# Leaving GpSimd's drain out of the two block ends of an attention and mixture-of-experts kernel

## The chip, the cores and the metric

The kernel runs on one core of a Trainium2 chip. A core has a matrix engine (PE, with its weight loads PEld), a vector engine (DVE), a scalar engine (ACT), GpSimd (POOL) and SyncE (SP), which each run a list of instructions of their own and meet only through semaphores. The metric is the device time of one execution in microseconds, the median of several runs.

## What is computed

For 32 sequences of 256 tokens of width 256: cross attention with 16 heads against a context of the same length, then a feed-forward layer with a shared part and 8 experts, of which each token takes two.

```python
x = x + _L0_xattn_ref(ctx_2048, _layernorm(x, axis=-1), L0_xattn_b, itok_Bx1_68_817)
x = x + _L0_ffn_ref(_layernorm(x, axis=-1), ...)

def _L0_ffn_ref(x, sw1, sw2, sw3, ew1, ew2, ew3, rw, rb):
    shared = (silu(x @ sw1) * (x @ sw2)) @ sw3
    probs = jax.nn.softmax(jnp.einsum('btd,de->bte', x, rw) + rb, axis=-1)
    w, idx = jax.lax.top_k(probs, TOP_K)
    ...
    return shared + routed
```

## The kernel before

The program is two blocks, one after the other. In each, every engine has a list of its own (a function under `@block.sync`, `@block.gpsimd` and so on).

**Block 1** (`attention_phase`, opened on line 440, its end recorded under line 324) runs through the 32 sequences in a software pipeline: attention, second layer norm, routing logits, ranks, and the shared part for the first 28 sequences. From the fifth step on it also scatters the normalized rows of earlier sequences to the list of the expert that each token chose: SP loads the rows twice into `stages` (`load_stage`, line 272), Pool writes each token's gate beside it and issues 4 indirect DMAs for a sequence (`scatter`, line 294). Block 1 does this for 28 sequences, 14 pairs of them, so 112 DMAs. SP's list ends with waits for everything that the block has stored, those scatters among it (line 508). Pool's list ends with the rank of the last sequence (line 592).

**Block 2** (`expert_phase`, opened on line 1213, its end recorded under line 1159) first scatters the last four sequences (16 more DMAs of Pool). SP waits for these, then loads, run by run, the rows of one expert's tile (line 1229) and that expert's three weight matrices (line 86). There are 45 runs: 2 of the shared part, 28 routed ones of 512 tokens, and 15 of 256. In each, PE turns the rows (line 1343), multiplies with the gate and up weights (line 1360) and with the down weights (line 1380); ACT and DVE split the operands in two parts and apply the gating; ACT scales the result into `y_out` (line 1435); Pool takes the token numbers (lines 1291 and 1297) and adds 128 rows at a time to the output in memory with an indirect DMA (line 1304): 4 in a wide run, 2 in a narrow one, 150 in all. Pool's list ends with a wait until all 150 adds have landed.

A `PEq`, `POOLq` and so on in the profile is the engine's list, not its datapath. `hold` and `wait_for` (lines 74 and 67) are helpers that wait on a semaphore.

Of the kernel before, what the change touches and what calls it, by code (L numbers as in the profile page):

```python
# [297 lines left out]
def attention_phase(nc, sh, rt, x, ctx, itok, att_b, rw, rb, out, xn_dram, slots_dram, ident, first_rows, first_w, first_split):  # L298
# [25 lines left out]
    with ExitStack() as st:  # L324
# [112 lines left out]
            for b in range(B - 4, B + 1):  # L437
                single(b)

        block = st.enter_context(nc.Block())  # L440

        @block.sync
        def _(sp):
# [694 lines left out]
def expert_phase(nc, sh, rt, xn_dram, slots_dram, shared_w, routed_w, out, ident, rows0, w_raw0,  # L1138
# [20 lines left out]
    with ExitStack() as st:  # L1159
# [50 lines left out]
        up_done, silu_done, h_done, h_hi_ready, h_lo_ready = map(  # L1210
            sem, "up_done silu_done h_done h_hi_ready h_lo_ready".split())
        y_done, y_ready = sem("y_done"), sem("y_ready")
        block = st.enter_context(nc.Block())

        def added_by(n, part=None):
# [400 lines left out]
def build(nc, x, ctx, itok, att_b, sw1, sw2, sw3, ew1, ew2, ew3, rw, rb, out):  # L1617
    sh = Shape(x, ctx, ew1)
    flat = lambda a: a.rearrange("b s d -> (b s) d")
    rows = lambda n, r: nc.dram_tensor(n, [r, sh.ROW], F32).ap()  # L1620
    xn_dram, slots_dram = rows("xn_rows", sh.TOK), rows("slot_rows", sh.ROWS)
    shared_w, routed_w = (sw1, sw2, sw3), (ew1, ew2, ew3)
    with ExitStack() as st:
        sb = lambda n, s, d=F32: st.enter_context(nc.sbuf_tensor(n, s, d))
        sem = lambda n: st.enter_context(nc.semaphore(n))
        rt = Routing(nc, sh, st)
        ident = sb("ident", [P, P])

        rows0 = sb("rows0", [P, sh.TILE // P, sh.ROW])
        w_raw0 = sb("w_raw0", [P, 3 * sh.D * sh.HID // P])  # L1630
        rows_ld, w_ld = two_sems(sem, "rows_ld"), two_sems(sem, "w_ld")
        split0 = (sb("w_hi0", [P, 3 * sh.D * sh.HID // P], F32R), sb("w_lo0", [P, 3 * sh.D * sh.HID // P], F32R),
                  sem("w_hi_ready"), sem("w_lo_ready"), sem("w3_lo_ready"))
        attention_phase(nc, sh, rt, flat(x), flat(ctx), itok, att_b, rw, rb, out, xn_dram, slots_dram, ident,
                        (rows0, rows_ld[0]), (w_raw0, w_ld[0], shared_w), split0)
        expert_phase(nc, sh, rt, xn_dram, slots_dram, shared_w, routed_w, out, ident, rows0, w_raw0,
                     rows_ld, w_ld, split0)
# [21 lines left out]
```

How the kernel before makes its waits and increments, by code:

```python
def wait_for(eng, ready, value):  # L64
    if not isinstance(value, int) or value > 0:
        eng.wait_ge(ready, value)
# [2 lines left out]
def hold(eng, passed, ready, value):  # L70
    if not isinstance(value, int) or value > 0:
        eng.wait_ge(ready, value)
        eng.sem_inc(passed, 1)
# [75 lines left out]
    def setup_pool(self, pool):  # L150
        g, sh = self.nc.gpsimd, self.sh
        mask = self.stages[:, 0, 0, 0, 0:P]
        g.memset(self.minus_one[:], -1.0).then_inc(self.masks_ready, 1)
        g.memset(self.before_e[:], 0.0).then_inc(self.masks_zero, 1)
        g.memset(mask, 0.0).then_inc(self.masks_zero, 1)
        g.memset(self.ones[:].bitcast(F32), 1.0).then_inc(self.masks_ready, 1)
        pool.wait_ge(self.masks_zero, 2)
        g.affine_select(out=self.before_e[:], in_=self.before_e[:], compare_op=ALU.is_ge, fill=1.0, base=0,
                        pattern=[[-1, sh.E], [1, sh.E]], channel_multiplier=0).then_inc(self.masks_ready, 1)
        g.affine_select(out=mask, in_=mask, compare_op=ALU.is_ge, fill=1.0, base=0,
                        pattern=[[-1, P]], channel_multiplier=1).then_inc(self.masks_zero, 1)
        pool.wait_ge(self.masks_zero, 3)
        g.tensor_copy(self.before_k[:], mask).then_inc(self.masks_ready, 1)
        pool.wait_ge(self.masks_ready, 4)
# [1 line left out]
    def setup_dve(self, dve):  # L167
        v, sh = self.nc.vector, self.sh
        dve.wait_ge(self.iota_ready, 3)
        v.tensor_copy(self.expert[:], self.expert_i[:]).then_inc(self.state_ready, 1)
```

## Time and profile before

| | us |
|---|---|
| median of 3 runs | 1691.82 (1691.1 to 1692.29) |
| the profiled execution, device time | 1694.49 |
| its span, first to last instruction | 1692.4 |
| busy: PE, DVE, ACT, POOL | 1567.4, 1235.6, 972.6, 904.0 |

The span is cut into two parts by the barrier on line 324, at about 989.7 us. In both parts PE is the busiest engine. The page gives shares over the whole span; for single instructions of the barriers one has to ask for the lines 324 and 1159.

### The profile page before, as it was taken

Reading aid. Unit: us, or ns where it says so; the run is one execution under the profiler, and the core shown is the slowest. Engines: PE = TensorE matmul, PEld = TensorE weight load, DVE = VectorE, ACT = ScalarE, POOL = GpSimd, SP = SyncE. Lnnn points to the kernel's source line nnn. Section 1 sums busy time; section 2 is a strip of 40 time slices with the busy share of each in tenths; the row PEclk is TensorE's granted clock in tenths of the full one; section 3 lists DMA queues with packets and bytes.
Section 4 is the critical chain, followed back from the end, with each engine's and each line's share of the span. In section 5 each row is a group of like instructions: output and inputs, shape, how many; then the busy total and the mean of one; then the engine's idle time right before and its main releaser. Section 6 shows DMA issues by size and latency. Waiting matters only on the chain. (4 is left out here: it accounts for less than half of the span.)

```text
span 1692.4 us, 40708 instructions
## 1 busy us (share of the span) xinstructions
PE 1567.4 (93%) x12580; PEld 1305.0 (77%) x12580; DVE 1235.6 (73%) x2925; ACT 972.6 (57%) x1814; POOL 904.0 (53%) x1338
## 2 busy tenths in 40 slices
PE   5999999899999999989989758999999999999997
PEld 3777777777777777767777447888988888899997
DVE  6788888888888888888888754556565565656774
ACT  3765565555565555555556524555555555656774
POOL 6445666666576676666666444343443434435444
PEclk9999999999999999999999968999999999999999
DMA  5322323223232242332332446666666666657884
GB/s 213 120 76 84 125 83 125 98 91 128 81 127 91 82 136 87 115 103 81 125 100 90 138 141 192 157 148 141 164 142 156 142 141 164 145 141 175 216 225 77
DMA packets 164489, 218.56 MB, mean 129 GB/s; under 512 B 12492, under 2 KB 123596, under 8 KB 164428
## 3 DMA queue, kind: packets, MB, share of 16 engines
q1 hardware_dynamic: 136684, 181.20, 33.0%
q0 software_dynamic: 27744, 36.59, 12.8%
q8 instruction: 33, 0.54, 0.1%
q14 instruction: 28, 0.23, 0.0%
HBM read 141.09 MB, written 76.66 MB: 129 GB/s over the span
## 5 line engine op out<-in xcount | busy, mean ns | idle before, releaser
L1304 POOL DMA_INDIRECT out_rows<-y_out,idx x150 | 236.6, 1577 | 383.5 <-ACT y_out L1435 334.0
L659 DVE TENSOR_REDUCE negm<-s_ps 128x2 f32<-128x512 f32 x512 | 328.4, 682 | 25.8 <-PE s_ps L910 23.1
L846 ACT ACTIVATE prob<-st_ps 128x512 f32<-128x512 f32 x512 | 279.8, 603 | 39.2 <-PE st_ps L922 32.6
L858 ACT CAST k_rows<-tp 128x512 fp32r<-128x512 f32 x128 | 75.4, 589 | 190.4 <-PE tp L896 190.4
L1499 DVE TENSOR_TENSOR w_lo<-w_raw,w_hi 128x1024 fp32r<-128x1024 f32 x132 | 160.4, 1224 | 29.2 <-ACT w_hi L1424 29.2
L1380 PE MATMUL y<-w_hi,h_hi 128*128 128x256 f32 x600 | 172.1, 287 | 9.5 <-DVE h_lo L1511 9.5
L1380 PE MATMUL y<-w_hi,h_lo 128*128 128x256 f32 x600 | 170.3, 284 | 0.0
L1380 PE MATMUL y<-w_lo,h_hi 128*128 128x256 f32 x600 | 170.2, 284 | 0.0
L951 PE MATMUL ff<-fx_hi,w_hi 128*128 128x256 f32 x448 | 138.9, 310 | 31.1 <-DVE fh L683 31.1
L910 PE MATMUL s_ps<-k_rows,q_rows 64*128 64x256 f32 x1024 | 142.1, 328 | 24.3 <-DVE negm L659 21.4
L910 PEld LDWEIGHTS s_ps<-k_rows,q_rows 64*128 64x128 f32 x1024 | 87.8, 190 | 94.6 <-issue 54.4
L294 POOL DMA_INDIRECT slot_rows<-stages,idx_s x128 | 130.1, 1017 | 56.4 <-issue 29.7
L1444 ACT ACTIVATE act_g<-gate 128x512 f32<-128x512 f32 (+1 forms) x180 | 94.9, 527 | 112.5 <-PE up L1360 110.8
L1493 DVE TENSOR_TENSOR x_lo<-tp_e,x_hi 128x1024 fp32r<-128x1024 f32 (+1 forms) x45 | 47.0, 1045 | 151.7 <-ACT x_hi L1419 151.7
L1511 DVE TENSOR_TENSOR h_lo<-h_full,h_hi 128x512 fp32r<-128x512 f32 (+1 forms) x180 | 107.9, 600 | 50.2 <-ACT h_hi L1450 50.2
L936 PE MATMUL pv<-prob,v_and_one 128*32 128x256 f32 x2048 | 139.2, 390 | 1.2 <-ACT prob L846 1.2
L1450 ACT CAST h_hi<-h_full 128x512 fp32r<-128x512 f32 (+1 forms) x180 | 98.8, 549 | 72.0 <-DVE h_full L1507 71.8
L922 PE MATMUL st_ps<-qm_rows,k_rows 64*128 64x256 f32 x1024 | 135.9, 335 | 3.5 <-ACT prob L846 3.4
L1360 PE MATMUL gate<-x_hi,w_hi 128*128 128x512 f32 (+1 forms) x360 | 133.8, 372 | 3.7 <-DVE x_lo L1493 2.2
L1507 DVE TENSOR_TENSOR h_full<-act_g,up 128x512 f32<-128x512 f32 (+1 forms) x180 | 107.5, 597 | 40.5 <-ACT act_g L1444 39.8
L1424 ACT CAST w_hi<-w_raw 128x1024 fp32r<-128x1024 f32 x132 | 136.2, 1042 | 0.6 <-DMA w_raw<-in_L_ffn_ew 0.6
L951 PE MATMUL ff<-fx_hi,w_lo 128*128 128x256 f32 x448 | 129.2, 288 | 0.0
(211 smaller groups left out, 4390.6 us busy)
## 6 DMA issues: line engine op xcount, KB each, us to landing
w_raw<-in_L_ffn_ew SPq DMA_DIRECT2D x129, 512.0 KB, 4.9
slot_rows<-zeros SPq DMA_DIRECT2D x43, 516.0 KB, 9.5
stages<-xn_rows SPq DMA_DIRECT2D x64, 258.0 KB, 5.0
c_in<-in_ctx SPq DMA_DIRECT2D x32, 512.0 KB, 4.2
rows<-slot_rows SPq DMA_DIRECT2D x28, 516.0 KB, 4.3
xn_rows<-xn SPq DMA_DIRECT2D x32, 258.0 KB, 2.5
x_in<-in_x SPq DMA_DIRECT2D x32, 256.0 KB, 4.5
x_res<-in_x SPq DMA_DIRECT2D x32, 256.0 KB, 2.7
```

What stands on the lines that cost most here:

```text
L294: g.indirect_dma_start(xn_rows, bass.IndirectOffsetOnAxis(ap=self.idx[p][:, c, j:j + 1], axis=0), self.stages[:, p, c, j, :], None).then_i ...
L659: v.tensor_reduce(negm[:, j, mine], s_ps[:, a * HALF:(a + 1) * HALF].rearrange("p (h s) -> p h s", h=2), AX.X, ALU.max, negate=True).then_ ...
L846: a.activation(prob[:, s % 4, cols], st_ps[:, cols], ACT.Exp).then_inc(exp_done, 1)
L910: last = t.matmul(s_ps[:, c0:c0 + S], q_rows[half[hh], pair, j * P:j * P + P], k_rows[p][half[hh], pair, :], start=True, stop=True)
L922: last = t.matmul(st_ps[:, c0:c0 + S], k_rows[p][half[hh], u, kt * P:kt * P + P], qm_rows[half[hh], u, :], start=True, stop=True)
L936: last = t.matmul(pv[OW * r:OW * (r + 1), g % 2, :], v_cols[p][:, kt, h, :], prob[:, u % 4, c0:c0 + S], start=(kt == 0), stop=(kt == J - 1))
L951: last = t.matmul(ff[:, n, :], a[:, at:at + P], x_part[:, c, :], start=(k == 0), stop=(k == 5))
L1304: g.indirect_dma_start(out, bass.IndirectOffsetOnAxis(ap=idx[p][:, c:c + 1], axis=0), y_out[p][:, c, :], None, compute_op=ALU.add).then_in ...
L1360: last = t.matmul(bank[:, hc % 2, 0:w], a[:, at:at + P], b[:, c, 0:w], start=(k == 0), stop=(k == 3 * DC - 1))
L1380: last = t.matmul(y[:, k, c * D:(c + 1) * D], a[:, hc, tok:tok + P], b[:, at:at + D], start=(m == 0), stop=(m == 3 * HC - 1))
L1424: a.copy(w_hi[p][:, cols], w_raw[p][:, cols]).then_inc(w_hi_ready, 1)
L1499: v.tensor_tensor(w_lo[p][:, cols], w_raw[p][:, cols], w_hi[p][:, cols].bitcast(F32), ALU.subtract)\
```

## The change

Both blocks are opened with an argument that leaves Pool's drain out of their end.

```diff
@@ attention_phase
-        block = st.enter_context(nc.Block())
+        block = st.enter_context(nc.Block(no_gpsimd_drain=True))
@@ expert_phase
-        block = st.enter_context(nc.Block())
+        block = st.enter_context(nc.Block(no_gpsimd_drain=True))
```

## Rows read from the trace of the kernel before

**Rows 1.** The page's span; line, engine, operation, count, busy, idle; issues and landing.

```profile
span 1692.4 us, 40708 instructions
...
L1304 POOL DMA_INDIRECT out_rows<-y_out,idx x150 | 236.6, 1577 | 383.5 <-ACT y_out L1435 334.0
...
L294 POOL DMA_INDIRECT slot_rows<-stages,idx_s x128 | 130.1, 1017 | 56.4 <-issue 29.7
...
out_rows<-y_out,idx POOLq DMA_INDIRECT x150, 3.8
```

**Rows 2.** Windows: length, then PE, PEld, DVE, ACT, POOL, clock, DMA share, GB/s.

```profile
980.00:989.60 9.60, 0.00 (x0) 0.00 (x0) 0.00 (x0) 0.00 (x0) 0.22 (x1) 0.50 0.00 0
1029.00:1034.00 5.00, 5.00 (x16) 4.24 (x17) 1.23 (x1) 1.01 (x1) 3.44 (x4) 0.50 1.04 285
```

**Rows 3.** Line 324, block 1's end: shortest, median, longest in ns; first, last start.

```profile
L324 POOLq EVENT_SEMAPHORE  x2: 17/17/17, 989.6 to 989.6; - x2
...
L324 PEldq DRAIN  x1: 1907/1907/1907, 975.6 to 975.6; - x1
...
L324 SPq DRAIN  x1: 7/7/7, 976.4 to 976.4; - x1
L324 DVEq DRAIN  x1: 530/530/530, 977.7 to 977.7; - x1
L324 POOLq DRAIN  x1: 9499/9499/9499, 980.0 to 980.0; - x1
```

**Rows 4.** Timeline around the first barrier: start, length, what; idle before it.

```profile
980.05 0.22 POOL L592 TENSOR_TENSOR rank<-beats 128x16 f32<-128x16 f32 x1
989.76 0.38 SPq L272 DMA_DIRECT2D stages<-xn_rows  x1
```

**Rows 5.** Line 1648, the barrier before block 1.

```profile
L1648 POOLq DRAIN  x1: 174/174/174, 0.3 to 0.3; - x1
```

**Rows 6.** The chain that ended last, where it begins: start, length, what.

```profile
1020.79 2.45 DMA slot_rows<-stages,idx_s
...
1024.98 3.80 DMA rows<-slot_rows
...
1028.83 1.97 PE tp_e L1343 x8
```

**Rows 7.** Line 1159, block 2's end, columns as in rows 3.

```profile
L1159 POOLq EVENT_SEMAPHORE  x2: 17/17/17, 1692.2 to 1692.3; - x2
L1159 SPq DRAIN  x1: 13/13/13, 1655.3 to 1655.3; - x1
L1159 DVEq DRAIN  x1: 464/464/464, 1680.9 to 1680.9; - x1
L1159 PEldq DRAIN  x1: 1963/1963/1963, 1681.5 to 1681.5; - x1
L1159 ACTq DRAIN  x1: 506/506/506, 1683.5 to 1683.5; - x1
L1159 POOLq COMPARE_BRANCH  x1: 41/41/41, 1689.2 to 1689.2; - x1
L1159 POOLq DRAIN  x1: 2805/2805/2805, 1689.3 to 1689.3; - x1
```

**Rows 8.** POOL's timeline at the 112th to 116th adds.

```profile
1509.92 1.55 POOL L1304 DMA_INDIRECT out_rows<-y_out,idx  x1 [0.30 <-issue]
...
1521.91 1.58 POOL L1304 DMA_INDIRECT out_rows<-y_out,idx  x1 [9.44 <-ACT y_out L1435]
1526.12 1.55 POOL L1304 DMA_INDIRECT out_rows<-y_out,idx  x1 [2.63 <-issue]
1527.97 2.33 POOL L1304 DMA_INDIRECT out_rows<-y_out,idx  x1 [0.30 <-issue]
1530.61 2.41 POOL L1304 DMA_INDIRECT out_rows<-y_out,idx  x1 [0.30 <-issue]
```

**Rows 9.** POOL's timeline, the first add of the second run.

```profile
1048.01 1.57 POOL L1304 DMA_INDIRECT out_rows<-y_out,idx  x1 [15.07 <-ACT y_out L1435]
```

**Rows 10.** POOL's timeline, the 130th add.

```profile
1592.01 1.65 POOL L1304 DMA_INDIRECT out_rows<-y_out,idx  x1 [0.30 <-issue]
```

**Rows 11.** ACT's timeline, the next run's two scalings into `y_out`.

```profile
1598.61 0.83 ACT L1435 ACTIVATE y_out<-y,meta 128x256 f32<-128x256 f32 x2
```

**Rows 12.** POOL's waits from 989 to 1024: total, times, longest in us.

```profile
POOL stages L289 <- DMA stages<-xn_rows: 2.0, 2, 1.5
```

## The prediction

> **What bounds the kernel now.** I read the page first: the span is 1692.4 us, and Pool issues 128 scatters and 150 adds through its own DMA queue (software_dynamic on the page) [rows 1]. Then I looked for time in which the whole core waits, since the change touches nothing but the two places where all engines meet. The windows show one such place: from 980.0 to 989.6 us PE, DVE and ACT have no work at all, Pool has 0.22 us, and the DMA share is 0.00 [rows 2]. The instructions on line 324, where block 1 ends, say who is late. SP's drain is at 976.4, after it has waited for all 112 scatters of block 1 (14 pairs of rows, 8 each), so they have landed by then; PE's drain runs from 975.6 for 1.91 us, DVE's from 977.7 for 0.53 us. Pool's drain starts at 980.0 and takes 9.499 us; Pool's two barrier steps follow at once, at 989.6 [rows 3]. Pool's last computation of the block, the rank, runs from 980.05 for 0.22 us, and the next work of any engine, SP's load of a stage, starts at 989.76 [rows 4]. So Pool's drain alone holds the barrier for 9.5 us, about 9.2 us of it after Pool's own last listed work (989.5 - 980.27), with no transfer under way. The drain at the program's start, ahead of which no software DMA was issued, took 0.174 us [rows 5].
>
> Who needs the barrier? Everything: block 2's first load, first transpose and first DVE work all come after it. From there the startup of block 2 is a chain of loads and scatters of SP and Pool: the last scatter is issued at 1020.79 and lands 2.45 us later, SP loads the first routed rows at 1024.98, and PE turns them at 1028.83 [rows 6]. From then on the chain that ended last is PE's matmuls, up to the last tile. A start that is earlier by x is thus earlier by x at 1028.83, if no step of this startup is longer.
>
> At the end, block 2's barrier on line 1159: ACT's drain is over at 1684.0, SP's, DVE's and PE's before it. Pool passes its wait for the last add at 1689.2, then its drain takes 2.805 us from 1689.3, and the barrier steps follow at 1692.2 [rows 7]. Nothing comes after that in the span.
>
> **The change part by part.** It removes two instructions of Pool and adds one barrier step to each of the other four engines at each block's end, since their drain and their post to the barrier are now two instructions. No other instruction moves on any engine.
>
> The four added posts: a barrier step of Pool is 0.017 us long [rows 3], and all four engines arrive about 1.8 us or more before Pool (DVE's drain is over at 978.24, Pool's sequencer arrives at 980.02; at the end 1684.0 against 1689.3). They cost nothing; were an engine the last one, it would be some hundredths of a microsecond.
>
> Block 1's drain: without it Pool's sequencer goes to the barrier at 980.02 in place of 989.52. That gives 9.5 us. If the barrier had to wait for the rank all the same it would be 9.23 (989.50 - 980.27); but nothing in the new program waits for it there, and DVE's first reader of the rank has a semaphore of its own. What is late next is still Pool, by its sequencer, at 980.02; DVE is 1.8 us ahead. I take 9.5.
>
> Does the startup keep it? Its first steps are SP's loads, and the DMA engines idle from 980.0 on before as after [rows 2]. PE's granted clock is the one thing that need not shift along: it is 0.50, the lower of the two levels (1.2 GHz), in the idle stretch and again from 1029 to 1034, where PE is busy for all 5.00 us and bounds the kernel [rows 2]. That work at the full level would take half of it. Between a clock that is up at once and one that stays low twice as long lies -2.5 to +2.5 us; since the wait ahead of that stretch shifts as a whole, I take 0, and let the range hold +-1.
>
> Block 2's drain: 2.805 us, at the very end, with nothing beside it: 2.8 us. Its lower bound is 0, if what it does is then done between the last instruction and the end of the device time (the profiled run's time is 1694.49, 2.1 us over its span).
>
> What does the drain do? Two prices: 9.5 us behind 112 software DMAs, and 2.8 us behind 166 (16 scatters and 150 adds). So it isn't a fixed price, nor one per DMA since the last drain. One place between them looks as if the queue were being put in order without a drain: around the 129th software DMA after block 1's drain (the 113th add), an add is followed by 2.63 us of idle instead of 0.30, and two more take 2.33 and 2.41 us instead of 1.55 [rows 8]. Together that is 2.33 + 0.78 + 0.86 = 4.0 us of Pool. If DMAs that are finished stay listed until that moment, some 34 are left for the last drain, and both drains cost 83 to 85 ns for one (9.5/112; 2.8/34). That is my reading, an estimate. It says that without drains the upkeep comes when the queue is full: at the 129th DMA of the program, the first add of block 2, and once more near the 129th add. After the first tile's adds Pool idles 15.07 us [rows 9], so 4.0 us go unseen. In the later part a tile's last add starts at 1592.01 and lands about 3.8 us on [rows 1, 10], near 1595.8, and the next use of that output buffer by ACT is at 1598.61 [rows 11]: 2.8 us of slack, so at most 1.2 us would show, once. I take 0 and keep 1.2 for the range.
>
> Sum against the profiled run: 9.5 + 2.8 = 12.3 us of 1694.49, that is 1682.2. The profiled run lies 2.67 us above the median of the plain ones, 1691.82; against that the forecast is **1679.5 us**, 0.7% faster.
>
> **The rivals.** *The drain doesn't make the work, it only shows it.* Pool might be busy with its queue until 989.5 in any case, and without a drain its first instruction of block 2 would wait as long. Then only SP, PE and DVE start earlier; of Pool's chain only its waits for stage loads, 1.5 us in the longest, would go [rows 12], and the end may or may not give its 2.8: 1691.82 - 1.5 - 2.8 = 1687.5, or 1690.3. Against it: between 978.27 and 980.27 Pool ran its rank steps (the last one stands in [rows 4]) while all scatters were down, which a Pool held by other work would not do. 7%.
> The Trainium skill, page "PSUM — Partial Sum Buffer", section "Engine vs sequencer instructions", says that a drain waits for its engine to go fully idle. By that rule alone the drain would have been over at 980.27, after 0.25 us, and the change would be worth no more than that there; the trace has 9.5 us, so either a drain does more or the engine was busy with what no row lists, which is this rival.
>
> *The end's work is done anyway*, behind the last instruction of the span: 9.5 us alone, 1682.3. For it: the device time goes on 2.1 us past the span. 12%.
> The Trainium skill, page "Runtime: NRT & Kernel Launch", section "The ~15µs preamble/postamble breakdown", lists a wait for all engines and a reset of DMA rings behind each kernel; no run here shows these, and by it this rival's 1682.3 would be the time if that wait includes the same upkeep.
>
> *The upkeep comes due in one piece and partly in the open*, at block 2's scatters: with the 4.0 us of rows 8 on the startup chain, 1679.5 + 4.0 = 1683.5. 7%.
>
> *Slower*: without drains the queue is full when block 2 begins, and each of its 16 scatters, which lie on the startup chain one after the other, first has to retire an older DMA. At the slowest add's extra, 0.86 us [rows 8], that is 13.8 us, 1693.3: no change. Beyond (12.3 + 3.4)/16 = 0.98 us for each it is slower; at 1.4 it would be 1701.9. For it: the two slow adds. Against it: they are two, and the adds behind them take 1.55 to 1.65 again. 3%.
>
> **How the numbers follow.** Both terms in full: 70%, 1677.5 to 1681.5 with the clock, the slack and the 1.2 us that the three runs differ. End term lost 12%, open upkeep 7%, work that stays 7% (half of it just inside 0.2%), slower 3%, other 1%. The range 1677.5 to 1684.5 holds the first three. About 0.2%, 3.4 us, is what a measurement can tell from no change. Faster by more: 0.70 + 0.12 + 0.07 + 0.035 = 0.92; within: 0.05; slower: 0.03.
>
> **What would show it.** On line 324 no drain of Pool, barrier steps near 980.1, SP's first load of block 2 near 980.2; PE's first routed transposes near 1019.3; on line 1159 barrier steps right behind the wait for the last add, near 1679.8, and a span near 1680. The slow adds should sit elsewhere, at the first adds of block 2 and near the 129th. The forecast is wrong if Pool's first instruction of block 2, or a scatter there, is longer by microseconds, or if the time beyond the span grows by about 2.8.

## The result, and the profile after

The changed kernel takes 1680.7 us (median of 4 runs, 1680.65 to 1682.09); the kernel before, run beside it, 1691.46 (4 runs). The ratio is 0.9931, interval 0.992 to 0.9943, so 0.7% less time. The forecast was 1679.5.

The profiled execution has a span of 1680.3 us where it was 1692.4, 12.1 us less. Line 324, block 1's end, answers to [rows 3] (columns as there):

```profile
L324 POOLq EVENT_SEMAPHORE  x2: 17/17/17, 976.7 to 976.8; - x2
...
L324 PEldq DRAIN  x1: 1908/1908/1908, 972.3 to 972.3; - x1
...
L324 SPq DRAIN  x1: 7/7/7, 973.2 to 973.2; - x1
L324 DVEq DRAIN  x1: 530/530/530, 974.4 to 974.4; - x1
```

Pool has no drain there. It is still the last to come, as before, and it now comes straight from its rank. The timeline around the barrier answers to [rows 4]:

```profile
976.72 0.21 POOL L592 TENSOR_TENSOR rank<-beats 128x16 f32<-128x16 f32 x1
976.89 0.38 SPq L272 DMA_DIRECT2D stages<-xn_rows  x1
...
976.93 0.45 PE L1343 MATMUL tp_e<-ident,rows 128*128 128x128 f32 x1 [2.81 <-PEq L324]
```

The next work starts 0.17 us after the rank's start; it was 9.71 us (989.76 - 980.05). PE sat idle for 2.81 us, which is the time by which it is ahead of Pool in block 1. Line 1159, block 2's end, answers to [rows 7]:

```profile
L1159 POOLq EVENT_SEMAPHORE  x2: 17/17/17, 1680.1 to 1680.2; - x2
...
L1159 PEldq DRAIN  x1: 1915/1915/1915, 1672.2 to 1672.2; - x1
L1159 ACTq DRAIN  x1: 504/504/504, 1674.1 to 1674.1; - x1
L1159 POOLq COMPARE_BRANCH  x1: 41/41/41, 1679.9 to 1679.9; - x1
```

From passing the wait for the last add to the barrier steps it is 0.2 us (1679.9 to 1680.1); before it was 3.0 (1689.2 to 1692.2). The time beyond the span went from 2.1 to 1.8 us (1682.09 - 1680.3), so it hasn't taken the work over.

Between the two ends something became longer. The chain that ended last, where it begins, answers to [rows 6]:

```profile
1011.29 2.49 DMA slot_rows<-stages,idx_s
...
1015.51 3.77 DMA rows<-slot_rows
...
1019.32 1.97 PE tp_e L1343 x8
```

From block 2's first load to the first routed transposes the startup took 39.07 us (989.76 to 1028.83). Now it takes 42.43 (976.89 to 1019.32), 3.4 us more. Its steps from the last scatter on are the same (8.03 and 8.04 us), so the excess lies in Pool's part, up to the last scatter. Pool's timeline there (length, and in brackets the idle time before):

```profile
981.56 1.12 POOL L294 DMA_INDIRECT slot_rows<-stages,idx_s  x1 [0.83 <-POOL stages L289]
984.76 1.30 POOL L294 DMA_INDIRECT slot_rows<-stages,idx_s  x1 [2.08 <-issue]
986.36 0.96 POOL L294 DMA_INDIRECT slot_rows<-stages,idx_s  x1 [0.30 <-DVE owner L250]
...
991.02 1.44 POOL L294 DMA_INDIRECT slot_rows<-stages,idx_s  x1 [0.30 <-DMA slot_rows<-stages,idx_s]
...
994.03 1.60 POOL L294 DMA_INDIRECT slot_rows<-stages,idx_s  x1 [0.30 <-issue]
...
1003.04 1.75 POOL L294 DMA_INDIRECT slot_rows<-stages,idx_s  x1 [0.30 <-issue]
```

Ahead of the second scatter of block 2, the program's 114th software DMA, stand 2.08 us of idle that nothing listed explains. The same scatter of the kernel before had 0.30:

```profile
994.67 1.12 POOL L294 DMA_INDIRECT slot_rows<-stages,idx_s  x1 [0.85 <-POOL stages L289]
996.10 0.98 POOL L294 DMA_INDIRECT slot_rows<-stages,idx_s  x1 [0.30 <-DVE expert_cross L223]
```

That pause is 1.8 of the 3.4 us. Longer scatters, of 1.25 to 1.75 us in place of 0.96 to 1.12, make 1.2, net of the two of 1.65 us that the kernel before has. Pool's small gate steps (lines 279 to 289) between the eighth scatter and the ninth make 0.7, and the way to the first scatter is 0.2 shorter.

The slow adds of [rows 8] have not moved; they follow the same add, the 113th:

```profile
1512.63 1.58 POOL L1304 DMA_INDIRECT out_rows<-y_out,idx  x1 [9.44 <-ACT y_out L1435]
1516.86 1.55 POOL L1304 DMA_INDIRECT out_rows<-y_out,idx  x1 [2.65 <-issue]
1518.71 2.32 POOL L1304 DMA_INDIRECT out_rows<-y_out,idx  x1 [0.30 <-issue]
1521.34 2.42 POOL L1304 DMA_INDIRECT out_rows<-y_out,idx  x1 [0.30 <-issue]
```

The windows of the startup answer to [rows 2]; length, then PE, PEld, DVE, ACT, POOL, clock, DMA share, GB/s:

```profile
976.70:986.30 9.60, 7.18 (x22) 6.09 (x23) 6.75 (x36) 1.01 (x1) 4.59 (x9) 0.50 0.90 291
1019.50:1024.50 5.00, 5.00 (x16) 4.23 (x16) 1.23 (x1) 1.01 (x1) 3.44 (x4) 0.50 1.06 293
```

The granted clock is 0.50 where it was 0.50, so the clock gave and took nothing at that place.

The two spans thus differ as follows: block 1's drain -9.5; block 2's drain -2.85; startup +3.4; from the routed transposes to the last add's wait +0.2 (660.34 and 660.58 us). The remaining -3.3 us is block 1 itself: Pool came to its end at 976.7 in place of 980.0. The change cannot touch that: over the nine profiled runs, here and below, whose block 1 is unchanged up to its end, this moment lies anywhere from 976.7 to 980.7, and its mean is 978.2 both for the four with the drain behind it and for the five without. So these 3.3 us are chance.

### The profile page after: what moved, and what is told of

Its sections match the earlier page's. It is cut to its first block and busy times, and to the rows that moved or that the text cites. A ratio compares the mean times of both kernels' runs of the same rounds, so it can differ in the third digit from the quotient of the medians.

```text
span 1680.3 us, 40714 instructions
## 1 busy us (share of the span) xinstructions
PE 1568.8 (93%) x12580; PEld 1306.1 (78%) x12580; DVE 1234.8 (73%) x2925; ACT 971.7 (58%) x1814; POOL 903.6 (54%) x1338
```

## The experiments

The question left by the result is where the startup's 2 to 3.4 us come from, and whether the reading of a list of finished DMAs that somebody has to clear holds. "Listed" below is that reading's word. Software DMAs are counted from the program's start: scatters 1 to 128, the first 112 of them in block 1, and adds 129 to 278.

### One drain at a time

Only block 1's drain left out:

```diff
@@ attention_phase
-        block = st.enter_context(nc.Block())
+        block = st.enter_context(nc.Block(no_gpsimd_drain=True))
```

> Only block 1 ends without Pool's drain; block 2 keeps it. If the two ends are independent, this gains what is left of the whole change without block 2's 2.8 us: about 10.8 - 2.8 = 8.0 us. Theory A (the drain's price is about 84 ns for each software DMA that is finished but still listed, and the list is cleared near the 129th DMA): the slow adds move to the first adds of block 2 and the last drain covers another number, 278 less a multiple of about 132, so 14 DMAs or 1.2 us. Theory B (the two drains know nothing of each other): block 2's drain stays at 2.8 us and the slow adds stay the 114th to 116th. The startup of block 2, from SP's first load to PE's first routed transposes, is 39.1 us before and 42.4 us in the changed kernel: if it is the missing drain that makes it longer, it is 42.4 here too.

Measured: 1684.8 us, ratio 0.9953 (0.994 to 0.9967), that is 8.0 us of 1692.25. The startup is 41.07 us (978.65 to 1019.72), less than the 42.4 expected, with the pause:

```profile
983.25 1.12 POOL L294 DMA_INDIRECT slot_rows<-stages,idx_s  x1 [0.83 <-POOL stages L289]
986.45 0.99 POOL L294 DMA_INDIRECT slot_rows<-stages,idx_s  x1 [2.07 <-issue]
...
999.35 1.25 POOL L289 COPY stages<-gates 128x4 f32<-128x4 f32 x1 [0.27 <-POOL gates L286]
```

So 9.5 us are saved and 2.0 paid back. Block 2's drain is as long as before, though 278 software DMAs without any drain stand ahead of it:

```profile
L1159 POOLq DRAIN  x1: 2808/2808/2808, 1680.3 to 1680.3; - x1
```

Only block 2's drain left out (the same line in `expert_phase`):

> Only block 2 ends without Pool's drain. The gain is the drain's length in the trace, 2.8 us, if nothing behind the span takes it over; 0 if it does. Block 1's drain stays at 9.5 us and the startup of block 2 at 39.1 us.

Measured: 1688.66 us, ratio 0.998 (0.9971 to 0.9989), 3.4 us with an interval of 1.9 to 4.9. Block 1's drain takes 9.495 us, there is no pause, and the startup is 39.0 us. The two savings, 8.0 and 3.4, add up to 11.4. The changed kernel's three comparisons gave 9.0 to 11.7, so the times show no effect of the two edits on each other, within some 2 us; and in the traces neither drain's length changes when the other is left out.

The changed kernel was run twice more, beside the later experiments:

> The changed kernel once more, as a base for the next ones on the same chip: about 10.8 us below before. If the pause ahead of the 114th software DMA belongs to it and not to one execution, it is there again, 2.07 us where 0.30 is usual, and the startup of block 2 is 41 to 42.4 us long.

> The changed kernel itself, as the neighbour of the run above: 2.08 us ahead of the 114th scatter, a startup of 42.4 us, 0.993 to 0.995 of the kernel before.

Measured: 0.9947 (0.9934 to 0.996) and 0.9935 (0.9913 to 0.9957). The pause is 2.08 and 2.07 us. The startup is 42.49 us in the one and 41.21 in the other. In the second the scatters behind the pause take 0.96 to 1.12 us, and the two of 1.65 us of the kernel before are missing. There, as in the run above with one drain (its line 289), it is Pool's small gate steps ahead of the ninth scatter that are longer. The kernel before has:

```profile
1008.35 0.19 POOL L289 COPY stages<-gates 128x4 f32<-128x4 f32 x1 [0.50 <-DMA stages<-xn_rows]
```

From the eighth scatter's start to the ninth's it takes 6.67 us in this second run and 4.99 in the kernel before; 6.3 to 6.7 in all seven runs with the pause, 4.5 to 5.0 in the seven without. So the pause always comes and costs 1.8 us. Behind it other steps of Pool get longer or shorter, and in sum the startup is 2.0 to 2.1 us longer than before in four of the seven runs and 3.3 to 3.4 in three. The long steps mostly run beside DVE's large conversions (`x_lo` and `w_lo`, 1.2 us each), in the kernel before too, and a pause shifts Pool against these; that this is what lengthens them was not tried.

### What a drain costs

A second drain directly behind the first:

```diff
@@ block 1, end of Pool's list
             pipeline(pool, iteration, -2, late_setup)
+            pool.drain()
```

> The kernel before with a second drain of Pool at the end of its list in block 1, directly ahead of the block's own. Theory 1, a drain clears what the queue has listed, at 82.5 ns each and 0.3 us at least: the first takes 9.5 us behind 112 software DMAs, the second, behind none, 0.2 to 0.3. Rival, Pool's datapath or its memory is what is waited for, or the price is one of the place: both take 9.5, or they share it. Time: theory 1 within 1 us of the kernel before, rival up to 9.5 us more.

Line 641 is the added drain, line 324 the block's own:

```profile
L641 POOLq DRAIN  x1: 9499/9499/9499, 977.9 to 977.9; - x1
...
L324 POOLq DRAIN  x1: 47/47/47, 987.5 to 987.5; - x1
```

The second takes 0.05 us. So the 9.5 us are no price of a drain as such: the first drain does or awaits something, and then it is done.

A drain early, before block 1's step 28, in the kernel that keeps both block ends:

```diff
@@ block 1, Pool's iteration
+                if isinstance(b, int) and b == B - 4:
+                    pool.drain()
```

> The kernel before, with one more drain of Pool at the start of the 29th step of block 1, behind 96 software DMAs; 16 more follow until the block's end. Theory A (about 84 ns for each listed DMA): the early drain takes 8.1 us and the one at the block's end 1.4 us. Theory B (a drain costs what it costs at its place, whatever ran before): the end's drain stays at 9.5 us. Theory C (a fixed price per drain): both 9.5 us. The startup of block 2 then begins after a short drain: if its 42.4 us in the changed kernel come from the queue not being cleared, it is near 39.1 here; if they come from the missing 9.5 us pause, it is near 42.4.

Measured: 1687.46 us in one run, with a startup of 39.19 us and no pause, though the drain at the barrier is short. The drains, and the last scatter that the early one meets:

```profile
L533 POOLq DRAIN  x1: 12082/12082/12082, 864.1 to 864.1; - x1
...
L324 POOLq DRAIN  x1: 1639/1639/1639, 981.0 to 981.0; - x1
...
866.72 0.96 POOL L294 DMA_INDIRECT slot_rows<-stages,idx_s  x1 [0.30 <-issue]
876.34 0.61 POOL L543 COPY v_and_one<-c_in 128x512 f32<-128x512 f32 x1 [8.65 <-issue]
```

Behind 16 DMAs the block's drain takes 1.64 us in place of 9.50 behind 112. Both include 0.25 us in which the rank still runs. So 96 more cost 7.86 us, 82 ns each, and what is left for none is below 0.1 us, as the second drain showed. The early drain's 12.08 us begin while Pool has three scatters to make; behind the last one, ended at 867.68, come 8.46 us for 96, about 0.6 us more than 82 ns each.

A drain in the middle of block 2, behind the loop over the wide runs:

```diff
@@ block 2, Pool's list
                 tile(i, 1, 0)
+            pool.drain()
             tile(SINGLE // 2 - 1, 0, 0)
```

> The kernel before, with one more drain of Pool in block 2 ahead of its 28th routed run, behind 16 scatters and some 112 adds since block 1's drain. Theory A: it takes 128 x 84 ns = 10.8 us, the slow adds behind it go away, and the last drain covers 38 adds, 3.2 us. Theory B: the last drain stays at 2.8 us. If adds are cheaper to clear than scatters (2.8 us for 166, 17 ns each), it takes about 2.2 us and the last drain about 0.6.

Measured: 1693.08 us in one run. The place was miscounted: the drain stands behind the 236th software DMA, not the 240th, so with 124 since block 1's drain and 42 ahead of the last one. The slow adds are gone. Pool's timeline at the mid drain and at the 241st to 244th:

```profile
1490.53 1.55 POOL L1304 DMA_INDIRECT out_rows<-y_out,idx  x1 [0.30 <-issue]
1491.52 1.00 POOL L1291 COPY meta<-rows 128x8 f32<-128x8 f32 x1
1499.32 0.19 POOL L1297 CAST idx<-meta 128x4 int32<-128x4 f32 x1 [6.81 <-issue]
...
1520.13 1.58 POOL L1304 DMA_INDIRECT out_rows<-y_out,idx  x1 [9.44 <-ACT y_out L1436]
1522.01 1.55 POOL L1304 DMA_INDIRECT out_rows<-y_out,idx  x1 [0.30 <-ACT y_out L1436]
1523.87 1.55 POOL L1304 DMA_INDIRECT out_rows<-y_out,idx  x1 [0.30 <-issue]
1525.72 1.55 POOL L1304 DMA_INDIRECT out_rows<-y_out,idx  x1 [0.30 <-issue]
```

```profile
L1320 POOLq DRAIN  x1: 10877/10877/10877, 1488.3 to 1488.3; - x1
...
L1159 POOLq DRAIN  x1: 3482/3482/3482, 1687.2 to 1687.2; - x1
```

The last drain fits: 42 at 83 ns are 3.48 us, and the 2.8 us of the other kernels are 34, which is just the number of adds behind the 244th, the last slow one. By this price the slow adds leave an empty list. The mid drain doesn't fit as well. It runs for 10.88 us from its start, but two adds are still to be made then; behind the last one's end, 1492.08, it takes 7.1 us, where 124 at 82 ns would be 10.2 (an estimate). Either it cleared while Pool still made adds, or fewer were listed.

### Why the pause

The kernel without the blocks' drains, but with the early one (both edits from above):

> The changed kernel with one drain of Pool in block 1, at the start of its 29th step, behind 96 software DMAs; both blocks end without one. Theory A (each finished software DMA stays listed until a drain, or until the queue clears the list by itself at every 128th, the 113th and the 241st): only 16 or 17 are left at the 113th, so the pause ahead of the 114th shrinks to a few tenths and block 2's startup to about 39.1 us, as in the run with two drains, while there is no 9.5 us wait at the barrier. Theory D (Pool's instructions of block 2 are fetched late when no drain gives them time): the pause stays at 2.07 us. The early drain itself costs 8.2 us and more of Pool in block 1; of that the run with two drains showed some 3 us in the time, so this run gives some 9 us below before.

Measured: 1687.74 us, ratio 0.9972 (0.9961 to 0.9983); the startup is 39.17 us, and the pause is gone:

```profile
989.58 1.12 POOL L294 DMA_INDIRECT slot_rows<-stages,idx_s  x1 [0.83 <-POOL stages L289]
991.00 0.98 POOL L294 DMA_INDIRECT slot_rows<-stages,idx_s  x1 [0.30 <-DVE past L220]
```

So a drain that begins some 125 us ahead, with 17 scatters between it and the place of the pause, saves the pause. The time is a miss: the early drain (12.0 us) was to be hidden in block 1, and it isn't. Pool's barrier steps come at 984.7; without it the block ends between 976.7 and 980.7. In the kernel with all three drains it was 981.0, so between nothing and 8 us of an early drain show.

A wait in place of the drain: five fills of a spare tile, each waiting for the one before, at the end of Pool's list in block 1, in the changed kernel.

```diff
@@ block 1, end of Pool's list
 ...
+            for n in range(5):
+                g.memset(pause[:], 0.0).then_inc(paused, 1)
+                pool.wait_ge(paused, n + 1)
```

> The changed kernel with five memsets of 128x2048 on Pool, one after the other, at the end of its list of block 1, on a buffer of their own: about 9 us of plain work in the drain's place. Theory A: the pause ahead of the 114th software DMA stays at 2.07 us, since nothing has cleared the list, and the time is 2 us above before's less 2.8 for block 2's end: about 1691. Theory D: the pause is gone, startup 39.1 us, and the time about 1689.5.

Measured: 1690.15 us in one run.

```profile
976.93 9.25 POOL L643 MEMSET pause<- 128x2048 f32 x5
...
994.43 0.98 POOL L294 DMA_INDIRECT slot_rows<-stages,idx_s  x1 [2.08 <-issue]
```

Pool is held up for 9.25 us, as long as the drain would have taken, and the pause is still 2.08 us, the startup 41.08. So what removes the pause is what a drain does and not the time that it takes. The same time for Pool's next instructions to arrive doesn't remove it either.

Is it the 113th DMA that brings the pause? Sixteen more of Pool's DMAs in block 1's first four steps should then move it to the 98th scatter. First as plain loads of 8 elements, in the changed kernel:

```diff
@@ block 1, Pool's iteration
 ...
+                if isinstance(b, int) and 0 <= b < 4:
+                    for k in range(4 * b, 4 * b + 4):
+                        g.dma_start(spent[0:1, E * k:E * k + E], rb.partition_broadcast(1)).then_inc(spent_ld, 16)
 ...
```

> The changed kernel with 16 more software DMAs of Pool, 32 bytes each into a spare buffer, 4 in each of the first four steps of block 1, in which Pool has no scatters yet. Theory A, with the list cleared by count: the 113th software DMA is then the 97th scatter, in block 1's 29th step, and the pause of about 2 us comes ahead of the 98th scatter; in block 2 no pause ahead of the 114th scatter, startup 39.1 us; the slow adds are 16 earlier (the 98th to 100th). The time is up to 2 us below the changed kernel's, less what the moved pause costs in block 1. If the pause goes by bytes or rows and not by count, or by the place in the program, it stays where it is, ahead of the 114th scatter, and the time does too.

Measured: 1685.14 us, ratio 0.9965 (0.9952 to 0.9978). The pause stays at the second scatter of block 2, the startup is 42.39 us, the slow adds stay:

```profile
984.87 0.98 POOL L294 DMA_INDIRECT slot_rows<-stages,idx_s  x1 [2.08 <-issue]
```

Then as indirect gathers of 128 rows:

```diff
@@ block 1, Pool's iteration
 ...
+                        g.indirect_dma_start(spent[:, k % 8, :], None, x,
+                                             bass.IndirectOffsetOnAxis(ap=rt.token_i[:, k:k + 1], axis=0)).then_inc(spent_ld, 16)
 ...
```

> The changed kernel with 16 more software DMAs of Pool in block 1's first four steps, each an indirect gather of 128 rows into a tile that nobody reads. The plain loads tried before (8 elements each) left the pause ahead of block 2's second scatter, 2.08 us, where it was. Theory 1, the queue tidies itself at fixed places in the sequence of its rows or indirect DMAs: the pause of about 2.1 us (0.30 usual) moves to ahead of the 98th scatter, inside block 1; ahead of the 114th it is 0.1 to 0.3; the three slow adds come 16 adds earlier, from the 226th scatter or add on; the startup of block 2 (first stage load to first routed transposes) falls from 42.4 to 39.1 us; the time is about 3 us below the changed kernel run beside it, less what the 16 gathers cost Pool early in block 1 (16 x 1.3 = 21 us of Pool, 0 to 3 us of it on the path). Theory 2, the pause belongs to the first scatters of block 2 by their place in the program: it stays at 2.08 ahead of the 114th, the startup stays at 42.4, the time is the changed kernel's or up to 3 us above it.

Measured: 1689.28 us, ratio 0.9968 (0.9957 to 0.9979), against 0.9935 of the changed kernel in the same series. The time is above the forecast for a pause that stays (up to 3 us over the changed kernel), as Pool comes to block 1's end at 987.1, 6 us or more late. The pause stays, the startup is 41.20, the slow adds stay:

```profile
995.15 0.97 POOL L294 DMA_INDIRECT slot_rows<-stages,idx_s  x1 [2.08 <-issue]
```

And as scatters of 128 rows, like the kernel's own, in the kernel before with both its drains:

```diff
@@ block 1, Pool's iteration
 ...
+                        g.indirect_dma_start(spent_rows, bass.IndirectOffsetOnAxis(ap=rt.token_i[:, k:k + 1], axis=0),
+                                             zeros[:, 0, :], None).then_inc(spent_st, 16)
 ...
```

> The kernel before, drains in place, with 16 more indirect scatters of 128 rows of 258 elements (into a tensor that nobody reads), 4 in each of block 1's first four steps. The gathers of the run before this did not move the pause; they read from memory, while scatters and adds write to it. Theory 1a, only writing DMAs count, and the queue tidies itself at the 113th and 241st of them: a pause of about 2 us ahead of the 98th scatter of the kernel's own, inside block 1; block 1's drain then finds about 16 listed and takes 1.6 us in place of 9.5; the slow adds come 16 adds earlier (226th to 228th of scatters and adds); the last drain finds 16 more and takes 4.1 us in place of 2.8. Theory 2a, a drain clears what is listed, but the pause and the slow adds belong to their places in the program: no pause in block 1, block 1's drain behind 128 takes 10.9 us, the slow adds stay at the 242nd to 244th, the last drain stays at 2.8. Time: 16 gathers at the same place made block 1 some 6 to 9 us longer; with that, theory 1a gives 1690 to 1693, theory 2a 1699 to 1702.

Measured: 1699.0 us, ratio 1.0032 (1.0021 to 1.0043). Block 1's drain, then the slow adds:

```profile
L324 POOLq DRAIN  x1: 9331/9331/9331, 985.0 to 985.0; - x1
```

```profile
1527.52 1.57 POOL L1312 DMA_INDIRECT out_rows<-y_out,idx  x1 [9.44 <-ACT y_out L1443]
1531.65 1.55 POOL L1312 DMA_INDIRECT out_rows<-y_out,idx  x1 [2.56 <-issue]
1533.50 2.42 POOL L1312 DMA_INDIRECT out_rows<-y_out,idx  x1 [0.30 <-issue]
```

Neither theory is met in full. The slow adds stay at the same adds, no pause shows at the 98th scatter, and the drain behind 128 scatters costs what it costs behind 112. It is 9.33 in place of 9.50 us only because the rank ends 0.09 us after its start here and 0.25 before; 9.24 us follow in both. So by the reading the 16 early scatters are not listed when the drain comes: they were cleared, though no pause in block 1 tells when, or they never counted.

What this settles: a drain removes the pause, even with 17 software DMAs between, and a wait of the same length doesn't. That the pause is work on a list of finished DMAs fits this, but no trace shows the list itself. What stays open is what makes it come where it comes. A count of DMAs from the program's start doesn't, by three runs. A count that begins with the kernel's own scatters would fit, as pause and slow adds are 128 DMAs apart; their places in the program would fit as well. A number of extra DMAs other than 16, or extra ones nearer to the pause, was not tried.

No version ran faster than the changed kernel.

## Why the prediction was right, and where not

**The barrier bounds the core, and Pool's drain holds it: right.** Without the drain the barrier opens as Pool's list arrives. The term of 9.5 us came in full, 0.17 against 9.71 us from rank to first load.

**The added posts: right,** nothing to be seen; the other engines still arrive 1.7 us or more ahead of Pool (DVE's drain is over at 974.9, Pool's steps come at 976.7).

**"The wait ahead of that stretch shifts as a whole": wrong.** This is the step that failed, and with it the 0 taken for upkeep: the start was to be earlier by x at the routed transposes "if no step of this startup is longer", and steps were longer. The startup grew by 2.0 to 3.4 us. A scatter of block 2 that comes microseconds later is also one of the signs that the prediction named against itself. The pause fits the third rival, upkeep in the open at block 2's scatters, which had 7% and was priced at the 4.0 us of [rows 8]. At this place it costs 1.8 us, and the other 0.2 to 1.6 are what Pool's scatters and gate steps behind it gain and lose.

**The reading of the list: its price right, its place wrong.** 82 to 83 ns for each listed DMA came back, between 16 and 112 of them and behind 42. The 34 for the last drain went into the reading, so they don't test it; but they stayed 34 when block 1's drain was left out. That the upkeep would come at the first add, hidden in Pool's idle time, and again near the 129th, did not: one pause came sixteen DMAs earlier, at a scatter on the startup chain, and the slow adds stayed where they were. The reading took 128 from the distance between a drain and the slow adds; the experiments with other drain places show that these adds stay where they are with block 1's drain, without it, and with an early one in its place, so the distance was no evidence for where a list without drains would be full. The price per DMA of a pause is no drain's price either: the pause with 113 listed costs 1.8 us, where a drain at 82 ns each would take an estimated 9.3.

**The drain does the work, it doesn't only show it: right.** Pool's first instruction of block 2 starts 0.18 us after the rank's start. The Trainium skill, page "PSUM — Partial Sum Buffer", section "Engine vs sequencer instructions", has a drain wait for its engine to go fully idle. The second drain, 0.05 us on an idle Pool, agrees with it as far as it goes. The 9.24 us that block 1's first drain spends after Pool's last listed work go with the number of software DMAs, by the measurements here, so more than Pool's listed work holds a drain.

**Block 2's drain, 2.8 us: right,** 2.85 us of the span, with the time beyond it not grown. This speaks against the second rival, of 12%.

**Slower, each scatter paying: wrong as thought.** One scatter pays, not sixteen.

**The sum:** 12.3 us were forecast. With the startup's 2.0 to 3.4 they would have been 8.9 to 10.3; the three comparisons gave 11.7, 9.0 and 11.0 us, each with some 2 to 4 us either way. That 1680.7 lies so near 1679.5 owes something to that spread: the run-to-run length of block 1 alone varies by 4 us.

## What to carry to other kernels

In these runs GpSimd's drain cost about 82 ns for each software DMA since the list was last cleared, after Pool's work was over. So look at it wherever a block ends behind many of them, and take it out where semaphores already wait for the DMAs, as SP's and Pool's own lists do here. Part of the work may come back as a pause at a later software DMA, so look at the first ones behind the barrier, not only at the barrier. Moving a drain into the middle of a block hides it only if Pool has slack there: of 12 us here, between nothing and 8 showed.

## What was not expected of the hardware

A drain directly behind another takes 0.047 us where the first took 9.499. A pause of about 2.1 us, in place of 0.30, comes ahead of the 114th scatter, block 2's second, in every kernel that has no drain at block 1's end or 17 scatters earlier, and 9.25 us of other work on Pool ahead don't remove it. Sixteen software DMAs issued some 60 us ahead of the kernel's first scatter move nothing and cost the later drain nothing, so either something had cleared them without a trace or they never counted.
